# Spreading one layer's mode weights over the images of the layer before, in a Fourier tower on one core

### What does this kernel compute?

```python
def spectral_conv(x, w):                       # w: 32 x 32 x 20 x 20, real, one set per layer
    x_ft = rfft2(x, norm='ortho')
    out = einsum("bixy,ioxy->boxy", x_ft[:, :, :20, :20], w)
    return irfft2(out put into zeros, s=(H, W), norm='ortho')
x = coords @ fc0_w + fc0_b                     # lift, 3 -> 32 channels
for sw, cw, cb in four layers:
    x = gelu(spectral_conv(x, sw) + einsum("bchw,oc->bohw", x, cw) + cb)
h = gelu(x @ fc1_w + fc1_b) @ fc2_w + fc2_b
h = h + attention(layernorm(h)); h = h + experts(layernorm(h))
```

### What does the change do?

The weights of the next layer are no longer sent by ScalarE in ten transfers of 640 KB right after the mixing stage. SyncE sends them in 50 transfers of 128 KB (1 KB per partition), one behind the pixel load of each of the images 4 to 53 of a layer. At the start of the program the order of loads changes too: the first image group goes ahead of the constants, only the first 168 columns of which are now loaded by SyncE; the second group goes ahead of the lift's weights; those are padded from 97 to 128 rows; and ScalarE issues its constant loads (and the rest of the DFT constants) after the tenth piece of the first layer's mixing weights instead of first.

```diff
-    parts = [fh_pair.reshape(128, 128), np.concatenate([fh_halves] * 4), np.concatenate([ih] * 2), *inv, fwd_plain, *fwd]
+    parts = [fh_pair.reshape(128, 128), fwd_plain, np.concatenate([fh_halves] * 4), np.concatenate([ih] * 2), *inv, *fwd]
...
-        lift_sb = sb("lift_sb", [97, KHH * 128])
+        lift_sb = sb("lift_sb", [128, KHH * 128])
...
-            sp.dma_start(consts[:, :], dft).then_inc(ld_dft, 16)
             sp.dma_start(x_a[0][:, :], x_rows[0]).then_inc(ld_a[0], 16)
+            sp.dma_start(consts[:, 0:168], dft[:, 0:168]).then_inc(ld_dft, 16)
+            sp.dma_start(x_a[1][:, :], x_rows[1]).then_inc(ld_a[1], 16)
             sp.dma_start(lift_sb[:, :], fc0_spec).then_inc(ld_lift, 16)
...
-            for q in range(1, QUADS):
-                if q >= 2:
-                    sp.wait_ge(pe_yx, q - 1)
+            for q in range(2, QUADS):
+                sp.wait_ge(pe_yx, q - 1)
...
+                def load_mix(c):
+                    after(sp, pe_mix, (layer + 1) * (MIXS // 4))
+                    sp.dma_start(mixw[:, 2 * c:2 * c + 2, :].rearrange("p m o -> p (m o)"),
+                                 mix_w[(layer + 1) * (MIXS // WCH) + 2 * c // WCH][:, 2 * c % WCH * 128:(2 * c % WCH + 2) * 128]).then_inc(ld_mix, 16)
...
+                    if layer < LAST and 4 <= i < 4 + MIXS // 2:
+                        load_mix(i - 4)
...
-                pe.wait_ge(ld_mix, (layer + 1) * 16 * (MIXS // WCH))
+                pe.wait_ge(ld_mix, 16 * (MIXS // WCH + layer * (MIXS // 2)))
...
-            for dst, src in (eight constants):
-                act.dma_start(dst, src).then_inc(ld_const, 16)
-
             for q in range(QUADS):
...
                 if q < MIXS // WCH:
                     act.dma_start(mixw[:, q * WCH:(q + 1) * WCH, :].rearrange("p m o -> p (m o)"), mix_w[q]).then_inc(ld_mix, 16)
+                if q == MIXS // WCH:
+                    for dst, src in ((consts[:, 168:696], dft[:, 168:696]), the same eight constants):
+                        act.dma_start(dst, src).then_inc(ld_const, 16)
...
-                if layer < LAST:
-                    after(act, pe_mix, (layer + 1) * (MIXS // 4))
-                    for c in range(MIXS // WCH):
-                        act.dma_start(mixw[:, c * WCH:(c + 1) * WCH, :].rearrange("p m o -> p (m o)"),
-                                      mix_w[(layer + 1) * (MIXS // WCH) + c]).then_inc(ld_mix, 16)
```

More of the change, by code:

```diff
@@ L131, in token_tower @@
         table = sb("table", [128, 1])
-        fwd_pair, fwd_h, inv_h = consts[:, 0:128], [consts[:, 128:192], consts[:, 192:256]], consts[:, 256:320]
-        inv_w = [consts[:, 320:448], consts[:, 448:576]]
-        fwd_plain, fwd_w = consts[:, 576:616], [consts[:, 616:656], consts[:, 656:696]]
+        fwd_pair, fwd_plain = consts[:, 0:128], consts[:, 128:168]
+        fwd_h, inv_h = [consts[:, 168:232], consts[:, 232:296]], consts[:, 296:360]
+        inv_w, fwd_w = [consts[:, 360:488], consts[:, 488:616]], [consts[:, 616:656], consts[:, 656:696]]
         ps = ctx.enter_context(nc.psum_tensor("ps", [128, 8, 512], f32))
@@ L177, in token_tower @@
         block = ctx.enter_context(nc.Block())
-        NCONST = 8
+        NCONST = 9
         FIRST, LAST = 0, LAYERS - 1
@@ L307, in lift @@
                 for k in range(KHH):
-                    last = mm(t_ps[:, k // 3, k % 3 * 160:(k % 3 + 1) * 160], lift_sb[:, k * 128:(k + 1) * 128], sx_sb[q % 2][:, :],
+                    last = mm(t_ps[:, k // 3, k % 3 * 160:(k % 3 + 1) * 160], lift_sb[0:97, k * 128:(k + 1) * 128], sx_sb[q % 2][:, :],
                               start=True, stop=True, skip_group_check=True)
@@ L484, in _ @@
         def _(act):
-            for dst, src in ((conv_sb[:, :, :], conv_w), (convb_raw[:, :], conv_b.to_broadcast([64, LAYERS * 128])), (fc1_sb[:, :, :], fc1_w),
-                             (fc1b_sb[:, :], fc1_b), (fc2_sb[:, :], fc2_w), (fc2b_sb[:, :], fc2_b.to_broadcast([128, 1])),
-                             (first_sb[:, :], first_w), (fc0_sb[:, :, :], fc0_w)):
-                act.dma_start(dst, src).then_inc(ld_const, 16)
             for q in range(QUADS):
@@ L495, in _ @@
                     act.dma_start(mixw[:, q * WCH:(q + 1) * WCH, :].rearrange("p m o -> p (m o)"), mix_w[q]).then_inc(ld_mix, 16)
+                if q == MIXS // WCH:
+                    for dst, src in ((consts[:, 168:696], dft[:, 168:696]), (conv_sb[:, :, :], conv_w), (convb_raw[:, :], conv_b.to_broadcast([64, LAYERS * 128])), (fc1_sb[:, :, :], fc1_w),
+                                     (fc1b_sb[:, :], fc1_b), (fc2_sb[:, :], fc2_w), (fc2b_sb[:, :], fc2_b.to_broadcast([128, 1])),
+                                     (first_sb[:, :], first_w), (fc0_sb[:, :, :], fc0_w)):
+                        act.dma_start(dst, src).then_inc(ld_const, 16)
             act.wait_ge(pe_comb, 1)
@@ L1268 @@
                 fc0[m, :, p, t, :, 48] = a[tok + "fc0_b"][:, None]
-    fc0s = _np.zeros((97, KHH, C, 4), f)
+    fc0s = _np.zeros((128, KHH, C, 4), f)
     for kh in range(MODES):
@@ L1296 @@
         "conv_w": conv.reshape(128, LAYERS, 64), "conv_b": convb.reshape(1, LAYERS * 128), "first_w": first.reshape(128, 128),
-        "fc0_w": fc0.reshape(128, 4, 128), "fc0_spec": fc0s.reshape(97, KHH * 128),
+        "fc0_w": fc0.reshape(128, 4, 128), "fc0_spec": fc0s.reshape(128, KHH * 128),
         "fc1_w": fc1.reshape(128, 2, F1F), "fc1_b": fc1b, "fc2_w": fc2.reshape(128, C),
```

### Where does the old version spend its time?

One profiled execution on the slowest core, in us unless ns is written; L12 is line 12 of the kernel. 1 busy time (PEld: TensorE's weight loads), 2 busy tenths in 40 slices (PEclk: granted clock), 3 DMA queues, 4 the chain that ended last, 5 costly groups with the idle time before them and its releaser, 6 DMA issues. The chain is left out here.

```text
span 1940.8 us, 99229 instructions
## 1 busy us (share of the span) xinstructions
PE 1688.2 (87%) x44176; PEld 996.7 (51%) x44176; DVE 1135.2 (58%) x1907; ACT 698.4 (36%) x903; POOL 90.9 (5%) x76
## 2 busy tenths in 40 slices
PE   6969999987799999859999988999999468686767
PEld 4846666665455555635555555333334143545343
DVE  4437777772588888438888853333333346464645
ACT  1313333321233333213333324555555334343433
POOL 0000000000000000000000000000000104040404
PEclk9879999997899999879999989999999759595959
DMA  5154444443577777267777732333333200000000
GB/s 175 58 212 140 140 140 140 142 155 138 200 250 253 250 249 256 81 244 248 254 250 254 250 143 98 120 119 120 120 123 123 66 1 5 7 5 5 4 1 5
DMA packets 106293, 269.16 MB, mean 139 GB/s; under 512 B 19198, under 2 KB 50623, under 8 KB 106080
## 3 DMA queue, kind: packets, MB, share of 16 engines
q1 hardware_dynamic: 71712, 140.36, 21.3%
q10 hardware_dynamic: 34496, 127.57, 18.8%
HBM read 138.91 MB, written 102.76 MB: 125 GB/s over the span
## 5 line engine op out<-in xcount | busy, mean ns | idle before, releaser
L617 DVE STREAM_TRANSPOSE u_sb<-ps 128x1024 f32<-128x1024 f32 x256 | 320.1, 1251 | 291.8 <-PE ps L354 291.8
L514 ACT ACTIVATE b_buf<-ps 128x1024 f32<-128x1024 f32 x256 | 261.6, 1022 | 606.2 <-PE ps L391 603.2
L391 PEld LDWEIGHTS ps<-consts,u_sb 64*64 64x64 f32 x16384 | 272.1, 136 | 123.0 <-issue 123.0
L634 DVE STREAM_TRANSPOSE y_sb<-ps 128x512 f32<-128x512 f32 x384 | 252.4, 695 | 101.2 <-PE ps L405 98.6
L391 PE MATMUL ps<-consts,u_sb 64*64 64x64 f32 x16384 | 298.1, 222 | 9.9 <-DVE u_sb L617 6.6
L354 PE MATMUL ps<-tt,consts 64*64 64x256 f32 (+1 forms) x2048 | 222.2, 453 | 50.8 <-DMA tt<-mixed 47.0
L625 DVE STREAM_TRANSPOSE x_turned_g<-b_buf 128x512 f32<-128x512 f32 x384 | 242.6, 670 | 2.5 <-ACT b_buf L514 2.5
L405 PE MATMUL ps<-x_turned_g,consts 32*64 32x256 f32 x6144 | 223.3, 395 | 6.5 <-issue 6.5
L380 PE MATMUL ps<-x_in,conv_sb 64*64 64x512 f32 x1536 | 211.1, 617 | 4.1 <-DVE mixed L606 2.7
L405 PEld LDWEIGHTS ps<-x_turned_g,consts 32*64 32x64 f32 x6144 | 116.6, 134 | 132.7 <-issue 113.9
L415 PEld LDWEIGHTS ps<-consts,y_sb 128*32 128x32 f32 x7680 | 90.7, 113 | 127.1 <-DVE y_sb L634 120.2
(11 more groups left out here) (142 smaller groups left out, 1350.2 us busy)
## 6 DMA issues: line engine op xcount, KB each, us to landing
x_pixels<-b_buf ACTq DMA_DIRECT2D x192, 512.0 KB, 5.8
x_in<-x_pixels SPq DMA_DIRECT2D x192, 512.0 KB
mixw<-in_mix_w ACTq DMA_DIRECT2D x40, 640.0 KB, 9.0
tt<-mixed SPq DMA_DIRECT2D x256, 60.0 KB
tt<-mixed SPq DMA_DIRECT2D x256, 40.0 KB
x_in<-in_x_cols SPq DMA_DIRECT2D x64, 64.0 KB
x_a<-in_x_rows SPq DMA_DIRECT2D x16, 192.0 KB, 3.8
h_tokens<-y_sb SPq DMA_DIRECT2D x128, 8.0 KB
```

The costliest lines, as they stand in the source:

```text
L391: last = mm(x_ps[x * 64:(x + 1) * 64, y, t * 64:(t + 1) * 64], u_sb[y * 64:(y + 1) * 64, t * 128 + x * 64:t * 128 + (x + 1) * 64], inv_h[y ...
L514: act.activation(b_buf[u][:, :], x_f, ACT.Gelu).then_inc(act_b, 1)
L617: dve.transpose(u_sb[:, :].rearrange("p (x o b) -> p o x b", o=C, b=2), u_ps.rearrange("p k (n o q) -> p o (k n) q", o=C, q=4)).then_inc(d ...
L634: last = dve.transpose(y_sb[:, :].rearrange("p (k c q) -> p c k q", c=C, q=4)[:, n * 16:(n + 1) * 16], ps[:, 2 + 4 * n:4 + 4 * n, 0:256].r ...
```

### What were the times without the change?

| | |
|---|---|
| median of 3 runs (lowest to highest) | 1946.18 us (1942.17 to 1950.77) |
| profiled execution, its span | 1942.57 us, 1940.8 us |
| TensorE matmul busy, share of the span | 1688.2 us, 87% |
| VectorE, ScalarE busy | 1135.2 us (58%), 698.4 us (36%) |
| stages by the trace: first stage; mixing stages start at | 0 to 72 us; 75, 444, 797 and 1152 us |
| DMA, mean over the span | 139 GB/s |

### What was expected?

TensorE was taken to bound the loops, and DMA with its tt waits the layer starts. From 1946.2 us, 49 for boundaries and 9 for the start came off and 2 was added: 1890 us, 1877 to 1904 in 8 of 10 cases.

### Faster or slower?

Change in run time: -0.96%.

The changed kernel took 1924.98 us (median of 5 runs, 1924.41 to 1928.48) against 1942.17 us of the kernel before (5 runs, 1939.62 to 1950.77): a ratio of 0.9904, 95% interval 0.9883 to 0.9924. It is faster by 1%, about 17 us, and not by the 56 us that were forecast. The profiled execution has a span of 1922.6 us (before 1940.8).

What follows compares the result with a forecast made beforehand.

Steps and rivals of the forecast that it cites:

- The boundaries give 49 us: First three layer boundaries: without the next weights' burst ahead of the tt transfers, nearly all 47.0 us of tt waits go.
- The start gives a net 9 us: Program start: most of TensorE's 10.2 us wait for the second image group goes, less about 2 us for ScalarE's issues.
- The nine issues of ScalarE: Middle of the first stage: ScalarE's constant loads, issued there, may give back about 2 us of the start's gain.
- 128 KB per image fit into the loops, with 2 us allowed for them: Layer loops: pieces add 27 GB/s to 244 GB/s, with 385 GB/s possible; 2 us allowed for later pixels or stores.
- Late pixels and tt: Second and third layer: pieces ahead in SyncE's queue let the clock fall, 70 us lost, about 1958 us; slower 0.02.
- TensorE bounds the loops, busy 277.85 of 285 us: Third layer's steady stretch: TensorE, busy nearly throughout at a granted clock of 0.99, sets the loop's time.

### Why was the prediction wrong?

**What moved the time.** Two of the sixteen DMA engines set the pace of the second and third layer, because they alone carry each image's 100 KB of tt (its mixed spectrum) besides their sixteenth of everything else. The 128 KB pieces of the next layer's weights gave each of them 8 KB more per image, and the image went from 4.58 to 4.92 us. With the pieces left out of these two layers the image took 4.58 us and the kernel 1889.9 us; with half of tt left out and all pieces kept it took 4.42 us and the kernel 1866.5 us. With nothing left out, but each tt transfer cut into two of 20 rows, half of them sent by GpSimd, 72 of 82 steady images took under 4.5 us and the kernel 1910.2 us. Worked out per image, each of the two carried 50 KB of tt, 32 KB of pixels and 32 KB of stores before, 114 KB in 4.58 us, and with the 8 KB of a piece 122 KB in 4.92 us: 24.9 and 24.8 KB per us, the same rate. With half of tt it would be 97 KB, an estimated 3.9 us by that rate, less than the 4.42 us that were then measured and that the first images of the loops show without any such limit.

That it is two engines is read from the packets: 16 of a store's 128 packets, and 2 of its 16 end marks, go by themselves some 2.7 us behind the rest, and a tt transfer leaves two arrivals on its semaphore behind its packets where a pixel load leaves 16. The Trainium skill, page "DMA: Bandwidth & Descriptors", section "Why a DMA increments its semaphore by 16 and not by 1", says why: the engines that a transfer uses are the largest number up to 16 that divides the slowest dimension above one on both sides. The source of tt begins with two partitions and its target with 40, so that the number is 2; the trace agrees, by its 16 and 112 packets.

**Step by step:**

- *The boundaries give 49 us.* They gave 14.1 + 15.0 + 15.7 = 44.8 us. The waits for tt of up to 8.8 us went down to 1.7 us or less, as forecast. The rest is a mis-sized term: the way from the first convolution to the third image behind the fourth mixing stage (9.32 us) was taken as the model, but behind the third it is 11.42 us. There the granted clock was 0.50 (1.2 GHz) from 804.8 to 810.0 us, and the first matmuls on tt took 1.55 us; in the same place behind the fourth it was 1.00 (2.4 GHz), and they took 0.86 us.
- *The start gives a net 9 us.* It gave 10.6 us. Before, the 97 packets of the lift's weights went one every 0.1 us or so, from 5.1 to 16.4 us, and the last 8 of the second image group's 128 packets came only behind them; padded to 128 rows, the same load's packets went within 1.7 us. By the same rule of the Trainium skill 97 rows, a prime number, are carried by one engine; the trace's single file of packets agrees. The nine issues of ScalarE cost one wait of 1.7 us, as supposed.
- *128 KB per image fit into the loops, with 2 us allowed for them.* This is the step that failed. It compared the loop's 244 GB/s and its share of 0.70 with the 385 GB/s of the burst of weights behind a mixing stage. Both are means over sixteen engines, and the burst was a load that kept all of them busy (share 0.99). The loops took 33.7 us more in the second and third layer. Late pixels and tt were named as the way to a slower result, together with a falling clock, and priced at 0.7 us per image; the image became 0.34 us longer, at a granted clock of 0.99 to 1.00. The reason given for it, the pieces standing ahead of tt in SyncE's queue, was wrong: sent from GpSimd's queue, the same pieces left the image at 4.90 us and the kernel at 1921.9 us. The Trainium skill says on the same page, section "Issuing engines are not separate DMA queues", that transfers from every queue end on the same sixteen engines, and this run agrees.
- *TensorE bounds the loops, busy 277.85 of 285 us.* This reading of the profile was wrong too. In the same 150 us of the second layer TensorE was busy for 148.99 us before the change and for 148.85 us with half of tt, yet it executed 4994 matmul records in the one and 5168 in the other. TensorE did wait for tt in the kernel before: its matmuls on tt started 0.13 us behind tt's last arrival and 1.19 us behind the start of the work ahead of them, where with half of tt that was 0.98 us. The wait showed as no idle time because the profile models the ends of matmuls: the row ahead lasts 1.16 us in both. A loop at 4.58 us had no slack for DMA, since 4.58 us was already the two engines' pace. With each tt transfer of the kernel before cut into two, and nothing else changed, 58 of 82 steady images took under 4.5 us, where none had.
- *Not in the forecast:* 4.1 us in the first layer's loop. There TensorE stood 3.2 us with no releaser near the loop's entry, where before it stood 0.6 us there after a wait for tt of 5.6 us. An instruction load of 16 KB runs from 110.5 to 111.4 us inside this pause (109.49 to 112.70 us), and one ran at 119.0 us inside the wait for tt before; that TensorE stood for its instructions is likely by this, but no run shows it.

### What carries over to other kernels?

Before filling "free" DMA time, ask how many engines each transfer of the loop uses: one narrow transfer per iteration can fill two engines while the mean share stands at 0.7, and then every byte sent from any queue costs time. Compare the pace of the steady iterations with that of the first undisturbed ones, by one instruction per iteration and not by busy time. Cutting a narrow transfer into more pieces needs its issues counted too, as those may fill the engine that sends them.

### What did the runs show of the hardware that was not expected?

- Two DMA engines full, and the mean share only 0.74; with the narrow transfer halved, the mean rate rose from 261 to 278 GB/s although fewer bytes were sent per image.
- TensorE busy 99% of the time at 4.58 us and at 4.42 us per image, on the same work.
- Four issues of 20-row transfers between places in SBUF took SyncE 3.2 to 4.4 us, some 0.8 to 1.1 us each, where two of 40 rows took 1.08 us.
